# Three key reads in flight instead of two, and the sixteen maxima steps regrouped to begin one tile later

**Trace summary.** One profiled execution on the slowest core, in us unless ns is written; L12 is line 12 of the kernel. 1 busy time (PEld: TensorE's weight loads), 2 busy tenths in 40 slices (PEclk: granted clock), 3 DMA queues, 4 the chain that ended last, 5 costly groups with the idle time before them and its releaser, 6 DMA issues. The chain is left out here.

```text
span 1217.5 us, 41433 instructions
## 1 busy us (share of the span) xinstructions
PE 1079.6 (89%) x18314; PEld 720.9 (59%) x18314; DVE 805.7 (66%) x1435; ACT 642.5 (53%) x774; POOL 525.9 (43%) x630
## 2 busy tenths in 40 slices
PE   4479898999999999999999999997575699999996
PEld 2246565566665566666666666665444567777775
DVE  7887686788887787888778788884369851111115
ACT  5226565666666666666656666666352133333331
POOL 8786444556455645564555546530384310000001
PEclk8679899999999999999999999999986789999999
DMA  6967856666666566666666566540100000000001
GB/s 251 288 188 203 226 176 204 182 191 189 192 178 204 178 193 179 193 190 192 177 182 187 180 192 191 178 125 3 38 1 0 1 1 18 18 18 17 17 17 34
DMA packets 62865, 164.24 MB, mean 135 GB/s; under 512 B 7904, under 2 KB 18784, under 8 KB 62560
## 3 DMA queue, kind: packets, MB, share of 16 engines
q1 hardware_dynamic: 62688, 161.64, 43.6%
HBM read 117.88 MB, written 43.54 MB: 133 GB/s over the span
## 5 line engine op out<-in xcount | busy, mean ns | idle before, releaser
L620 ACT ACTIVATE probs<-score 128x1024 f32<-128x1024 f32 (+1 forms) x416 | 426.0, 1024 | 257.5 <-PE score L822 254.7
L654 DVE TENSOR_REDUCE mx<-maxps 128x2 f32<-128x802 f32 (+1 forms) x512 | 486.2, 986 | 92.3 <-PE maxps L804 90.7
L839 PE MATMUL pvps<-probs,v 128*17 128x128 f32 x6656 | 226.9, 275 | 1.8 <-issue 1.8
L521 POOL CAST kparts<-kf 128x400 bf16<-128x400 f32 (+1 forms) x128 | 68.1, 532 | 322.7 <-ACT kf L584 295.5
L822 PEld LDWEIGHTS score<-qc,kst 64*128 64x128 bf16 x6656 | 122.6, 96 | 126.5 <-ACT probs L620 82.9
L822 PE MATMUL score<-qc,kst 64*128 64x64 bf16 x6656 | 172.0, 192 | 24.1 <-ACT probs L620 19.7
L804 PE MATMUL maxps<-kst,qc 64*64 64x401 bf16 (+1 forms) x2048 | 172.2, 358 | 22.3 <-DVE mx L654 13.0
L839 PEld LDWEIGHTS pvps<-probs,v 128*17 128x17 f32 x6656 | 162.8, 97 | 13.2 <-issue 1.8
L1462 DVE SCALAR_TENSOR_TENSOR acc<-ps_dn,swe,acc 128x128 f32<-128x128 f32 x128 | 36.0, 344 | 171.9 <-PE ps_dn L1500 154.3
L1396 ACT ACTIVATE hT<-ps_up 128x512 f32<-128x512 f32 x128 | 76.0, 598 | 139.2 <-PE ps_up L1511 139.0
L789 PE MATMUL misc<-wv,ctxT 128*128 128x128 f32 (+1 forms) x832 | 129.7, 296 | 2.9 <-DVE v L684 1.4
(11 more groups left out here) (171 smaller groups left out, 699.7 us busy)
## 6 DMA issues: line engine op xcount, KB each, us to landing
kst<-k_scr SPq DMA_DIRECT2D x192, 400.2 KB, 4.3
k_scr<-kparts SPq DMA_DIRECT2D x32, 1200.8 KB, 5.1
ctxT<-in_ctxT SPq DMA_DIRECT2D x32, 800.5 KB, 6.8
kst<-in_mask SPq DMA_DIRECT2D x1, 3202.0 KB, 14.0
q_scr<-qc SPq DMA_DIRECT2D x6, 384.0 KB, 6.9
qc<-q_scr SPq DMA_DIRECT2D x6, 384.0 KB, 8.4
wup<-in_w_up SPq DMA_DIRECT2D x8, 256.0 KB, 2.7
wdn<-in_w_dn SPq DMA_DIRECT2D x8, 256.0 KB, 3.1
```

The lines of the kernel that those rows point to most:

```text
L620: nc.scalar.activation(probs[tile % NPR][0:n, :], score[0:n, :, :].rearrange("k a c -> k (a c)"), ACT.Exp).then_inc(exp_done, 1)
L654: nc.vector.tensor_reduce(mx2[:, chunk, 2 * quad:2 * quad + 2], maxps[s % 2][:, :, 0:MCH[chunk][1]], AX.X, ALU.max).then_inc(max_red, 1)
L839: last = nc.tensor.matmul(pvps[32 * g:32 * g + VW, r * P:(r + 1) * P], v[p][0:n, t, pair, :], moving[:, pair, :, :], start=(t == 0 and r = ...
```

**Timings so far.**

- median of three runs: 1220.55 us
- profiled execution, its own time: 1219.53 us
- its span: 1217.5 us
- mean granted TensorE clock: 0.95
- PE busy: 1079.6 us (89%)
- DVE busy: 805.7 us (66%)
- ACT busy: 642.5 us (53%)
- POOL busy: 525.9 us (43%)
- maxima reductions (L654, VectorE): 486.2 us, 512 of them, mean 986 ns
- exponentials (L620, ScalarE): 426.0 us, 416 of them, mean 1024 ns
- key reads kst<-k_scr: 192, 400.2 KB each, median 4.3 us to landing
- key writes k_scr<-kparts: 32, 1200.8 KB each, median 5.1 us to landing

**Computes.**

```
# x: (32, 64, 128), ctx: (32, 1601, 128), mask (32, 64, 1601) all true; 16 heads of width 8
def xattn(query, key, value, mask, Wq, bq, Wk, bk, Wv, bv, Wo, bo):
    q = split_heads(query @ Wq.T + bq)
    k = split_heads(key @ Wk.T + bk)
    v = split_heads(value @ Wv.T + bv)
    scores = einsum('bhqd,bhkd->bhqk', q, k) / sqrt(8)
    scores = where(mask, scores, 1e-09)
    attn = softmax(scores, axis=-1)
    x = einsum('bhqk,bhkd->bhqd', attn, v)
    return merge_heads(x) @ Wo.T + bo
x = x + xattn(layernorm(x), ctx, ctx, mask, ...)
x = x + linear_attn(layernorm(x), ...)
x = x + experts(layernorm(x), ...)
```

**Modification.** The six reads of a batch go over three semaphores instead of two, and read j waits for read j - 3 instead of read j - 2. Every semaphore then counts 32 in a batch instead of 48. The table of the maxima steps drops position -18 and starts at -17 with steps 0 and 1; the steps follow one each, with pairs at -12, -9, -8 and -7 (before: pairs at -17, -12, -8 and -7). The last step stays at -7, and the split of the maxima at -6. Sizes, buffers, and number of transfers are the same.

```
-MAX_AT = {-18: (0,), -17: (1, 2), -16: (3,), -15: (4,), -14: (5,), -13: (6,), -12: (7, 8), -11: (9,), -10: (10,),
-          -9: (11,), -8: (12, 13), -7: (14, 15)}
+MAX_AT = {-17: (0, 1), -16: (2,), -15: (3,), -14: (4,), -13: (5,), -12: (6, 7), -11: (8,), -10: (9,), -9: (10, 11),
+          -8: (12, 13), -7: (14, 15)}
...
-        k_scr_in, kst_in, q_in = sem("k_scr_in"), [sem(f"kst_in{i}") for i in range(2)], sem("q_in")
+        k_scr_in, kst_in, q_in = sem("k_scr_in"), [sem(f"kst_in{i}") for i in range(3)], sem("q_in")
...
         def keys_in(eng, b):
             for part in kst_in:
-                eng.wait_ge(part, b * 48 + 48)
+                eng.wait_ge(part, b * 32 + 32)
...
             def write_k(b, first):
                 if not first:
                     for part in kst_in:
-                        sp.wait_ge(part, b * 48)
+                        sp.wait_ge(part, b * 32)
...
                 for j, part in enumerate(K_OF_SLOT):
-                    if j >= 2 and not (isinstance(b, int) and b == 0):
-                        sp.wait_ge(kst_in[j % 2], b * 48 + 16 * (j // 2))
+                    if j >= 3 and not (isinstance(b, int) and b == 0):
+                        sp.wait_ge(kst_in[j % 3], b * 32 + 16)
                     src = k_scr[part, :, :, :, 0:SK].rearrange("a r p n -> (a r) p n")
-                    sp.dma_start(kst[buf][rows_of(j), :, 0:SK], src).then_inc(kst_in[j % 2], 16)
+                    sp.dma_start(kst[buf][rows_of(j), :, 0:SK], src).then_inc(kst_in[j % 3], 16)
```

**Predicted.** Cross-attention batches follow one another without a gap, so the time of a batch was taken to set the end. The terms -12 + 13 = +1 us, leaning slightly to the gain, gave 1219 us, between 1208 and 1229.

**After the run.** Change in run time: +6.1%.

The change made the kernel slower: 1292.24 us (median of ten runs, 1289.25 to 1298.41) against 1217.85 us for the kernel before (ten runs), a ratio of 1.061 (95% interval 1.058 to 1.065). The profiled execution has a span of 1296.2 us against 1217.5 us.

The account below looks back on a forecast made before the run.

Parts of the forecast that it names:

- What the reads bring: Cross-attention key reads: three in flight and a later first step remove irregular delays, 9 to 13 us, say 12 us.
- What the added pair costs: VectorE before the last four maxima steps: last reduction ends 0.42 us later, in some 30 batches, +13 us.
- Six steps in a row: VectorE at the batch's last maxima steps: six follow without a break, filling 0.51 us of idle time.
- The step that failed: Between last reduction and next projection: the split of the maxima and m_rows move by the same 0.4 us.
- The rival named ahead: Key reads: irregular delays come from key writes and other traffic and stay, 13 us paid in full, 1232 us; slower 0.26.

**Why the prediction was wrong.**

The forecast was a time within about 1% of the kernel before, a gain from the reads against a loss from the regrouped maxima. The kernel became 74 us slower (1292.24 against 1217.85 us).

The main cause is that the split of the maxima, a chain of small VectorE operations, begins about 0.4 us later and so runs beside GpSimd's split of the last quarter of the keys, which stretches it; TensorE then idles ahead of m_rows (the four matmuls that transpose the split maxima), and its clock falls to half for some 3 us in nearly every batch (20 of the 22 from 262 us on). With GpSimd's work in that stretch cut to 16 of 400 columns (the rest of the quarter was not split), and all of the change kept, the kernel took 1220.74 us instead of 1292.24 us, 0.4% above the kernel before. With the new order of the maxima alone, and the reads as before, it took 1297.67 us in one run, against 1215.83 us.

Point by point:

- **What the reads bring.** The forecast was that three reads in flight, with the later first step, take away irregular waits of 9 to 13 us. The direction was right and the size too large: with the reads changed alone the kernel took 1207.88 us against 1215.83 us, 0.994 of before (0.991 to 0.997), about 8 us less. The mean batch went from 24.46 to 24.10 us, and the recorded wait of TensorE for the keys from 9.1 to 0.5 us.
- **What the added pair costs.** The forecast was that the last reduction ends 0.42 us later, because VectorE fills 0.51 us of idle time with 0.93 us of work, and that a batch grows by as much. This term was nearly right in size: with GpSimd out of the way a batch took 24.54 us against 24.04 us, 0.50 us more. Part of that is luck. Six steps in a row were forecast; VectorE ran four, sat idle for 0.30 us and ran two, and TensorE waited for a reduction in the pair before the last (0.33 us) and no longer in the last one (0.20 us before). The last reduction still ended some 0.4 us later against TensorE's work.
- **The step that failed.** The forecast let the split and m_rows "move by those 0.4 us", which takes the operations between the last reduction and m_rows at the durations of the trace before. They don't keep their durations when they are moved. Three operations on 8 columns went from means of 188, 385 and 194 ns to 359, 706 and 747 ns, because each now ends only behind a GpSimd operation of 0.5 to 0.9 us that began just ahead of it. In a batch this costs 1.31 us: 25.85 us with TensorE kept busy during the wait, against 24.54 us with GpSimd's work cut. The trace before held the warning: the last small operation began 0.01 us ahead of GpSimd's long one, and the cast in the middle of the three, beside GpSimd's first, took 0.39 us where it takes 0.18 us with GpSimd's work cut.
- **The term that was missing.** A wait of 1.6 us on TensorE was not forecast, and still less what follows it. After TensorE was idle for that long and then partly idle, the granted clock stood at 0.50 for about 3 us, and the next projection took 1.86 us instead of 1.16 us. With five matmuls of no use put into the wait, m_rows was as late as before but the clock stayed at 1.00, and a batch took 25.85 us instead of 27.43 us: the clock alone costs 1.58 us in a batch, almost half of the loss. The changed kernel itself agrees: in two of 22 batches its clock stayed at 1.00 behind the same waits, and they took 25.94 us, 1.49 us less.
- **The sum.** 0.50 + 1.31 + 1.58 = 3.39 us, which is 27.43 - 24.04, as it must be for differences between successive runs. In 31 batches that would be 105 us; the whole kernel lost less, because the new reads take irregular delays away that the kernel before had (its mean batch was 24.46 us, not 24.04 us) and some batches keep the full clock. In time it goes 1.004 of before with GpSimd cut, 1.036 with the stretched split but a full clock, 1.061 with all of it.
- **The rival named ahead.** The way to a slower result was said to be that the irregular delays stay, for 1232 us. They mostly went away, and the loss came from elsewhere.

That lateness alone is enough was shown in the kernel before the change: one reduction of 0.55 us put ahead of the split made it take 1.050 times as long (one run each, 1266.62 against 1206.85 us), although no maxima step was moved. There TensorE had one gap of 1.62 us in a batch, without the second of 0.34 us, and the clock fell in 7 of 23 batches. Why it fell in some batches and not in others, in either kernel, stays open.

The Trainium skill has a rule for the first mechanism, in "SBUF — State Buffer", section "Who interferes with whom": VectorE and GpSimd share a pair of ports under an exclusive lock, so that a copy, a cast or a tensor_scalar in a two-port mode, or, beside a GpSimd operation that reads SBUF, one with two inputs in SBUF, waits until the GpSimd operation that started first has ended, while a tensor_reduce never does. The trace agrees: the three operations end 0.03 to 0.04 us after GpSimd's, and the 512 reductions keep their mean of 986 ns.

For the second it says, in "TensorE: Matmul & The Clock Gate", section "What's actually happening", that the clock is set by how busy TensorE has been of late. The runs agree: the same late m_rows with and without work in the wait gave 1.00 and 0.50 for the clock.

**What to carry to other kernels.**

When a change moves a chain of small VectorE operations, look at what GpSimd does at the new place and not only at the durations the chain had: here some 0.4 us of lateness cost 3.4 us in a batch. Price a gap on TensorE at more than its length when dense work stands behind it, and look at the granted clock there in stretches of 1 us, since the mean over the span (0.95 against 0.919) hardly shows it. Time the parts of a change apart: the reads alone were a gain of 0.6%, hidden under a loss ten times as large.

**What was not expected of the hardware.**

- Operations on 8 columns, 0.18 us alone, lasted up to 0.81 us beside a GpSimd operation, and ended 0.03 to 0.04 us after it.
- A gap of 1.63 us on TensorE, followed by one of 0.34 us, was followed by a granted clock of 0.50 for about 3 us in 20 of 22 batches, and in two it was not. With one gap of 1.62 us and none behind m_rows, in the kernel before with a late split, the clock fell in 7 of 23 batches (14 of them took 25.63 or 25.64 us, five took 27.13 us). A gap of 0.23 us followed by one of 0.34 us, with GpSimd's work cut, left it at 1.00 from 250 to 700 us.
- With three reads of 400 KB in flight instead of two, each takes longer (median 5.2 us with the reads changed alone, against 4.3 before and with the maxima changed alone), but the six are issued in 8.6 us instead of 10.6.
